# Scattering expert results by an integer row number carried in the tile, with a bound that drops padding rows

## What was changed

The destination number is written into the routed row as an integer instead of a float, and without the offset of the eight spare rows, which are gone. The cleared slots carry the number 2^24. The result scatter takes the row numbers directly from the loaded tile, with a bound of 8191; a number above the bound is skipped and its row is not written. The address instruction, its eight buffers and its semaphore are gone. There are 12 tile buffers in place of 8, and a load waits for the landing of the result scatter of the tile twelve before it.

```diff
-QRING = 8
+QRING = 12
+NOWHERE = 1 << 24
+Y_ROWS = 2 * B * S
...
-            "y_rows": scratch("y_rows", [YRING + 2 * B * S, D], F32),
+            "y_rows": scratch("y_rows", [Y_ROWS, D], F32),
...
-            pool.memset(k["zero_rows"][:], 0.0)
+            pool.memset(k["zero_rows"][:], 0.0).then_inc(pool_done, 1)
+            pool.wait_ge(pool_done, own.more())
+            pool.memset(k["zero_rows"][:].rearrange("p (r w) -> p r w", w=SLOT_W).bitcast(I32)[:, :, D:], NOWHERE)
+            pool.sem_inc(pool_done, own.back())
...
-        pool.tensor_scalar(r.h[:, :, D], r.token[:], float(YRING + S * (B * n + b)), None, ALU.add).then_inc(r.destined, 1)
+        pool.tensor_scalar(r.h[:].bitcast(I32)[:, :, D], r.token[:], float(S * (B * n + b)), None, ALU.add).then_inc(r.destined, 1)
...
-        y_to = [sb(f"y_to{i}", [P, 1], I32) for i in range(YRING)]
...
-        y_to_ready = sem("y_to_ready")
...
-            y_rows = k["y_rows"][YRING:, :].rearrange("(n b t p) d -> n b p t d", n=2, b=B, p=P)
+            y_rows = k["y_rows"].rearrange("(n b t p) d -> n b p t d", n=2, b=B, p=P)
...
             def load(n):
                 if n >= QRING:
-                    sp.wait_ge(y_to_ready, n - QRING + 1)
-                    sp.wait_ge(slots_t_ready, n - QRING + 1)
+                    sp.wait_ge(y_out[(n - QRING) % YRING], 16 * ((n - QRING) // YRING + 1))
...
-            def address(n):
-
+            def send(n):
                 pool.wait_ge(slots_loaded[n % QRING], 16 * (n // QRING + 1))
-                if n >= YRING:
-                    pool.wait_ge(y_out[n % YRING], 16 * (n // YRING))
-                pool.tensor_scalar(y_to[n % YRING][:], slots_in[n % QRING][:, D:], float(n % YRING), None,
-                                   ALU.max).then_inc(y_to_ready, 1)
-
-            def send(n):
-                pool.wait_ge(y_to_ready, n + 1)
                 pool.wait_ge(y_ready, n + 1)
-                pool.indirect_dma_start(k["y_rows"], bass.IndirectOffsetOnAxis(y_to[n % YRING][:, 0:1], axis=0),
-                                        y[n % YRING][:], None).then_inc(y_out[n % YRING], 16)
-
-            address(0)
-            address(1)
+                to = slots_in[n % QRING][:].bitcast(I32)[:, D:]
+                pool.indirect_dma_start(k["y_rows"], bass.IndirectOffsetOnAxis(to, axis=0),
+                                        y[n % YRING][:], None, bounds_check=Y_ROWS - 1,
+                                        oob_is_err=False).then_inc(y_out[n % YRING], 16)
+
             for n in range(ALL_TILES):
-                if n + 2 < ALL_TILES:
-                    address(n + 2)
                 send(n)
```

## The program it belongs to

```python
def _L0_ffn_ref(x, rw1, rb1, rw2, rb2, we1, be1, we2, be2):
    B, T, D, E, H, K = (2, 256, 128, 8, 512, 2)
    b, t, d = x.shape
    xt = x.reshape(b * t, d)
    n = xt.shape[0]
    logits = jax.nn.silu(xt @ rw1 + rb1) @ rw2 + rb2
    _, idx = jax.lax.top_k(logits, K)
    mask = jnp.zeros((n, E), bool).at[jnp.arange(n)[:, None], idx].set(True)
    w = jax.nn.softmax(jnp.where(mask, logits, -jnp.inf), axis=1)
    h = jax.nn.silu(jnp.einsum('nd,edh->enh', xt, we1) + be1[:, None, :])
    eo = jnp.einsum('enh,ehd->end', h, we2) + be2[:, None, :]
    y = xt + jnp.einsum('ne,end->nd', w, eo)
    return y.reshape(b, t, d)
...
h = _layernorm(x, axis=-1) * (1 + cb) + sb
x = x + gb * _L0_ffn_ref(h, ...)
```

## The kernel as it stood

| what | value |
|---|---|
| measured time, median of 3 runs | 1066.39 us (1064.64 to 1068.37) |
| profiled execution, its own time | 1065.34 us |
| span of the profiled execution | 1063.4 us |
| mean granted TensorE clock | 0.929 |
| PE busy | 880.5 us (83%) |
| DVE busy | 801.1 us (75%) |
| ACT busy | 724.0 us (68%) |
| POOL busy | 358.8 us (34%) |
| `y_rows` scatter on POOL, x78 | 91.6 us, mean 1174 ns |
| `slots` scatter on POOL, x64 | 63.1 us, mean 987 ns |

### Its profile

How to read it: one execution, slowest core, us unless ns; L and a number is a source line. 1 busy time by engine, 2 the same in 40 slices (tenths; PEclk the granted TensorE clock), 3 DMA queues, 4 the chain that set the end, 5 groups by cost and what they waited for, 6 DMA issues and landing times. The chain is left out here.

```text
span 1063.4 us, 18004 instructions
## 1 busy us (share of the span) xinstructions
PE 880.5 (83%) x5934; PEld 354.1 (33%) x5934; DVE 801.1 (75%) x1077; ACT 724.0 (68%) x1580; POOL 358.8 (34%) x662
## 2 busy tenths in 40 slices
PE   3346448999999989989998989998998769988972
PEld 1223001222222312222221222231222168988972
DVE  3896798999999898899989799989870125632366
ACT  0043005888888888888888878888888846555641
POOL 2242200000000135216025405303622527578873
PEclk9767557999999999999999999999999989999996
DMA  4036412044043000035100001100000112122443
GB/s 129 0 144 240 178 53 83 2 165 151 16 165 128 10 31 29 3 105 145 33 32 2 31 2 50 52 2 31 2 1 2 40 44 64 52 66 77 145 122 108
DMA packets 57050, 72.69 MB, mean 68 GB/s; under 512 B 9505, under 2 KB 37665, under 8 KB 56961
## 3 DMA queue, kind: packets, MB, share of 16 engines
q1 hardware_dynamic: 52416, 62.21, 17.9%
q0 software_dynamic: 4544, 9.35, 2.5%
HBM read 30.08 MB, written 41.06 MB: 67 GB/s over the span
## 5 line engine op out<-in xcount | busy, mean ns | idle before, releaser
L876 DVE TENSOR_REDUCE half_max<-ps_max 128x2 f32<-128x1024 f32 x512 | 600.8, 1218 | 67.3 <-PE ps_max L694 58.0
L809 ACT ACTIVATE probs<-ps_scores 128x512 f32<-128x512 f32 x1024 | 539.0, 603 | 93.8 <-PE ps_scores L715 92.2
L728 PE MATMUL ps_ctx<-probs,v_grp 128*32 128x512 f32 x2048 | 273.6, 606 | 0.7 <-ACT probs L809 0.7
L715 PE MATMUL ps_scores<-q_set,k_set 51*128 51x512 bf16 x1024 | 257.3, 387 | 15.9 <-ACT probs L809 12.1
L694 PE MATMUL ps_max<-k_set,q_set 48*128 48x512 bf16 x1024 | 192.8, 402 | 58.2 <-DVE half_max L876 45.1
L715 PEld LDWEIGHTS ps_scores<-q_set,k_set 51*128 51x128 bf16 x1024 | 68.5, 93 | 324.9 <-ACT probs L809 301.7
L1528 ACT ACTIVATE hid<-ps_up,w_tile 128x128 f32<-128x128 f32 x312 | 89.3, 369 | 55.7 <-PE ps_up L1694 55.6
L694 PEld LDWEIGHTS ps_max<-k_set,q_set 48*128 48x128 bf16 x1024 | 50.4, 95 | 165.0 <-DVE half_max L876 150.8
L1493 POOL DMA_INDIRECT y_rows<-y,y_to x78 | 91.6, 1174 | 39.4 <-DVE y L1565 23.8
L1694 PE MATMUL ps_up<-slots_t,w_tile 128*128 128x128 f32 x624 | 86.4, 283 | 6.7 <-DVE w_tile L1559 6.5
L1565 DVE TENSOR_TENSOR y<-ps_down,w_tile 128x128 f32<-128x128 f32 x78 | 22.7, 292 | 91.2 <-PE ps_down L1704 78.4
(11 more groups left out here) (197 smaller groups left out, 649.3 us busy)
## 6 DMA issues: line engine op xcount, KB each, us to landing
slots<-zero_rows SPq DMA_DIRECT2D x43, 387.0 KB, 5.8
q_terms<-parts SPq DMA_DIRECT2D x24, 256.0 KB, 2.5
k_terms<-parts SPq DMA_DIRECT2D x24, 256.0 KB, 3.2
q_set<-q_terms SPq DMA_DIRECT2D x32, 192.0 KB
k_set<-k_terms SPq DMA_DIRECT2D x32, 192.0 KB
slots_in<-slots SPq DMA_DIRECT2D x78, 64.5 KB, 1.9
rows<-y_rows SPq DMA_DIRECT2D x16, 256.0 KB, 4.9
w_all<-in_we SPq DMA_DIRECT2D x1, 2048.0 KB, 11.3
```

The source lines that it names most:

```text
L715: pe.matmul(bank[:], k_set[g % SETS][operand, u, tile * P:(tile + 1) * P], q_set[g % SETS][operand, u, c * BANK:(c + 1) * BANK], start=Tru ...
L728: ins = pe.matmul(ps_ctx[32 * head:32 * head + 32, :], v_grp[g % 2][:, tile, head, :], probs[:, s % RING, head, :], start=tile == 0, stop= ...
L809: act.activation(probs[:, s % RING, place, :], ps_scores[n % BANKS_S][:], ACT.Exp, scale=float(HD) ** -0.5).then_inc(slot_taken, 1)
L876: dve.reduce_max(half_max[g % 2][:, c, 2 * u:2 * u + 2, tile], ps_max[n % 2][:].rearrange("p (r n) -> p r n", r=2), axis=AX.X).then_inc(ma ...
```

## Measured

Faster: a run takes 0.97% less time than it did.

The changed kernel took 1056.69 us (median of 4 runs, 1054.16 to 1057.39) against 1066.7 us before (median of 4 runs, 1064.64 to 1068.37; 1066.39 is the median of the first three): a ratio of 0.9903 with a 95% interval of 0.9878 to 0.9928, so 10.0 us less. The two profiled executions took 1057.32 and 1065.34 us, with spans of 1055.4 and 1063.4 us.

The account below looks back on a forecast made before the run. The prediction took POOL's lag in the expert stage, which leaves PE waiting for tiles, as the bound. Savings of 6 (scatter phase) + 3 (row loads) + 1 (tail) = 10 us gave 1057 us, range 1050 to 1066.

Parts of the forecast that it names:

- POOL's pitch: Expert stage, 923 to 964 us: time per send falls from about 1.6 to 1.3 us, saving some 4 to 5 us.
- The scatter phase: Expert stage while POOL also scatters the last batch's rows: shorter pitch and deeper ring save 6 us of PE's waits.
- The row loads: Twelve loads of result rows in the expert stage: they start earlier, most of PE's 3.71 us wait goes, 3 us gained.
- The tail: End of the expert stage: about 1 us saved with less lag of POOL.
- The ring of twelve: Tile buffers of the expert stage: the deeper ring frees a load before the result ring binds, counted as 2 us.
- The way to the other side: Expert-stage sends: bounded scatter costs POOL 0.7 us more each, pitch about 2.0, kernel about 1080 us; chance of slower 0.11.
- Skipped padding rows: Result scatter of the expert stage: skipping these rows only lightens a queue that is little used; no gain counted.

## Looking back

### Why the prediction was right

The forecast was 1057 us, in a range of 1050 to 1066, with a gain of 10 us as 6 + 3 + 1. Measured were 1056.69 us and 10.0 us. The mechanism was right: POOL's time per tile while it is behind. The sizes of its terms were off, and their errors cancelled, so that the hit to 0.3 us is luck.

**The main cause** is one POOL instruction less per tile, the computation of the scatter address, in the tiles where POOL is behind. With the changed kernel otherwise as it is (twelve buffers, padding rows skipped) and this instruction put back, its result unused, the time is 1066.42 us against 1056.69 without it and 1066.72 for the kernel before. Put back for tiles 24 to 61 alone, where POOL is behind, it costs all of the gain too (1066.32 us); put back for the other 40 tiles it costs nothing (1056.51 us). POOL also scatters the 16 blocks of the last batch's rows, between tiles 24 and 33; it falls up to 18 us behind the results, and without the address up to 14.8 (the send of tile 34 after its result started).

**POOL's pitch, said to fall by 0.25 to 0.3 us a tile, 4 to 5 us over 18 sends.** The pitch was nearly right: from 4.17 to 3.85 us beside two scatters, and from 1.64 us on average to 1.29 without them. The address was counted with 0.21 to 0.23 us of its own; between the sends 34 and 61 it takes 0.21 to 0.60 us. The count was wrong: between 923 and 964 us the kernel before has 12 sends, not 18, so that the same 0.25 to 0.3 us give 3.0 to 3.6 us. The greatest lag did fall by 3.3 us.

**The scatter phase, said to give 6 us (the pitch, and 2 us for the deeper ring).** Over-sized: 4.5 us, up to the result of tile 44. The term that was mis-sized was that the shorter pitch and the deeper ring together cover most of the 6.2 us which PE waits for tiles because of POOL. Of these 6.2 us, 0.56 were the wait for the second tile at the start of the stage; in the scatter phase the kernel before has 5.6 us of them, and 2.3 remain after. All of PE's waits for tiles fell by 6.2 us, from 18.5 to 12.3, but 3.1 of that was its wait behind the row loads, and in the scatter phase a wait of DVE for a free result buffer came in, 4.4 us in two waits. The deeper ring by itself, in the kernel before, gave 2.4 us (1064.35 us, ratio 0.9974, interval 0.9962 to 0.9986) and showed the same shift: waits for tiles down from 18.5 to 12.8 us, 10.1 us of waits for result buffers in their place. At the result of tile 44 it had given 1.4 us (104.38 against 105.81 us after the first result), where 2 us were said. Most of the rest there is the address: put back on POOL in the changed kernel, it moves this result from 101.31 to 103.95 us, 2.6 us.

**The row loads, said to give 3 us.** Under-sized: 4.6 us, between the results of tiles 62 and 69. The reason given, that with less lag PE has more tiles in hand, held for one of two waits: PE waited 0.63 us in place of 3.71. The other was not counted: DVE, which joins these rows, had waited 1.89 us for them before and does not wait now. Both hang on when the twelve row loads are issued: 993.62 us in place of 1001.12. They go out 0.64 us behind the load of tile 67 (1000.48 us before, 992.98 after), and that load waits for POOL, in the kernel before for the address of tile 59 and after for the landing of tile 55's result. In all eight kernels this stretch is the longer the later the row loads come: 17.6 us where they are issued 8.5 us ahead of the result of tile 62, 22.2 us where it is 4.7 us (the kernel before), 24.6 us where it is 0.9 us.

**The tail, said to give 1 us.** It gave nothing: the last result came 9.13 us sooner (from the first one), and so had that of tile 69. From the last result to the end of the span it is 20.6 us after and 20.2 before.

**The ring of twelve, seen as a help of 2 us, is more than that.** The change also makes a buffer's release later: the load now waits until the result scatter has landed, not for an address that was computed before the send. With eight buffers and everything else as changed the kernel takes 1070.81 us, 14.1 above the changed kernel and 4.1 above the kernel before. So twelve buffers are a condition of the gain, which the prediction passed over. The page *Perfetto Trace Analysis* of the Trainium skill, section "DMA Instruction — SWDGE (GPSIMD)", says that the profiled end of a DMA from GpSimd is the end of descriptor generation and not that of the movement; the trace agrees: the send is busy for 0.98 us and lands 2.3 us after its issue (median after), and the load waits for the second.

**The way to the other side, a bounded scatter that costs POOL 0.7 us more per send, did not come.** No row had shown a price of a bound; the 0.7 us were assumed. A bounded send takes 0.98 us, and POOL's pitch was 1.29 us and not 2.0. In the kernel before, bound and skipping alone change nothing (1066.62 against 1066.72 us, ratio 0.9994, interval 0.9977 to 1.0011).

**Skipped padding rows, said to matter little.** Right: with the bound and the skipping alone, the queue of POOL's DMAs moved 0.9 MB less, 8.44 in place of 9.35 MB, for no time.

One thing stays open: what the later release of a buffer costs with twelve buffers. With the address put back everywhere, the changed kernel has twelve buffers and yet takes 1066.42 us, where the kernel before with twelve takes 1064.35. Up to the result of tile 62 it is even 0.6 us ahead (138.13 against 138.74 us after the first result); it loses in the row phase, where DVE waits 4.09 us for the rows against 1.20. Its row loads are issued 2.45 us later, counted from the first result. There the load of tile 67 waits for the landing of tile 55's result (sent at 997.67 us) and goes out at 1000.83, the row loads at 1001.47. In the other kernel this load waits only for an address and goes out at 994.38 us already; the row loads wait 4.65 us more, to 999.03, for the landing of tile 54's result (sent at 995.69). By the traces, 1.5 us of the 2.45 are the one send more, 0.5 us are sends that come later in the kernel with the bound, and 0.5 us the longer time from that send to the row loads (3.80 against 3.34 us). No run changes one of these alone.

### What to carry to other kernels

An engine that is busy a third of the time can still set the end of a stage, if it gets a burst of work and then needs long to work it off: look for the gap between when a result is ready and when that engine takes it, tile by tile, and for the chain of waits after the burst. An instruction taken off it pays where it is behind; here about 0.3 us a tile over 38 tiles was worth 9.8 us of 1066, and over the other 40 nothing. A ring's depth and the event that frees its buffer belong together: a buffer freed later needs a deeper ring, and a bulk load queued behind a ring's load inherits the wait of that load.

### What the runs showed of the hardware that was not expected

- A bound does not lengthen the scatter's instruction on POOL where DVE leaves it alone: 1.05 us behind an address with the bound, 1.04 to 1.05 without. From the result's start to the send's start it was 1.13 us with the bound and 1.05 without, when POOL stood waiting, in every kernel here: 0.08 us.
- An indirect DMA right behind a compute instruction of POOL took 1.04 us, and behind another indirect DMA 0.96 to 0.98. The unneeded address costs its own time and about 0.07 us of the next send.
- A send of 0.98 us took 1.55 us when a DVE instruction on two 128x1024 fp32 tiles (1.22 us) ran beside it; behind an address it took 1.62 us there with the bound and 1.70 in the kernel before. The *GPSIMD Engine Reference* of the Trainium skill, section "1. Specifications", says that GpSimd shares its SBUF interfaces with VectorE and contends with instructions that have two SBUF inputs; the traces agree, with 0.57 us for one such overlap. The send waits for results in these stretches, so it cost nothing here.
- DVE's copy of the weights (128x644 fp32, 0.49 us, once a tile) does the same to a send that starts while it runs, and there POOL can be behind. Behind an address such a send lasts to 1.40 or 1.41 us after the copy's start: 1.10 us for one that starts 0.31 us behind it (kernel before), 1.24 us at 0.17 and 1.32 us at 0.08 (twelve buffers alone), 1.34 us at 0.07 (with the bound). The line with 1.32 us and the copy beside it, from the timeline of the kernel before with twelve buffers, 933 to 934 us:

```profile
933.30 0.49 DVE L1559 COPY w_tile<-w_all 128x644 f32 x1
...
933.38 1.32 POOL L1493 DMA_INDIRECT y_rows<-y,y_to  x1 [0.27 <-POOL y_to L1487]
```

That kernel has no bound, so it is not the bound that lengthens the send. A send that starts first, by 0.05 us, takes 1.04 us. With the bound and the address on every tile, eight or nine of the 28 sends of tiles 34 to 61 fall there, in the kernel before none. With the address for tiles 24 to 61 only none does either, and yet the whole gain is gone, so it is not this that the address costs.
